# A relational-attention kernel: two near tiles in every group of edges instead of two and one in turn

### What does this kernel compute?

```python
# N = 6250 nodes, C = 64, E = 200000 edges sorted by dst, R = 50 relations
def agg(emb):                                    # L0, two hops
    h = concat([emb[head], emb[tail]]) @ fc_w.T + fc_b
    e = leaky(sum(h * relation_emb[edge_type], -1), 0.2)
    w = segment_softmax(e, head)
    return segment_sum(emb[tail] * w, head) + emb
for _ in range(2):
    emb = agg(emb); emb = emb / max(norm(emb), EPS)
x = layernorm(x + emb)
# L1: weight = GRU cell over FLAT = 4096 (w_ih, w_hh: 12288 x 4096)
out = relu(segment_sum((x @ weight)[row] * norm, col))   # with self loops
x = layernorm(x + out)
```

### What does the change do?

Every group now has two near tiles, over two and over three blocks, and two gathers. `near_tiles`, `near_width` and `per_land`, which depended on the group's parity, are gone. GpSimd's wait on `x_rdy` before a middle gather is gone with the middle gather. TensorE's first blocks come from one word for each group (three numbers) instead of one for two groups (five numbers). In the preparation eight columns of near records are gathered instead of six, and the arithmetic that finds the tiles' places is shorter.

```diff
-def pipelined(eng, n, body, table=None, top=0, link=None, each=2):
+def pipelined(eng, n, body, table=None, top=0, link=None, each=1):
...
-    NEAR_COLS = 6
+    NEAR_COLS = 8
+    NEAR = 2
...
-                        (pe_words, 2, (behind(group_first, 1, 2), behind(group_block, 2, 2), behind(group_first, 0, 2),
-                                       behind(group_block, 1, 2), first_b[0:1, :])),
+                        (pe_words, 1, (behind(group_first, 1, 1), behind(group_block, 2, 1), behind(first_b, 1, 1))),
...
-                def near_tiles(u):
-
-                    return 2 - u % 2
...
                         def head_rows(g, u):
...
-                            n = near_width(u) * P
+                            n = (GW + GW_B) * P
...
-                                for k in range(near_tiles(g), KT):
+                                for k in range(NEAR, KT):
                                     if k == KT - 1:
                                         wait_tick(pool, tick, p_turned, g0 + g - 6)
-                                    elif k > near_tiles(g):
-                                        wait_tick(pool, tick, x_rdy, g0 + g - 2)
...
                                 parts = [(0, 0, GW, first + w * GW)]
-                                if near_tiles(u) == 2:
-                                    parts.append((1, GW, GW_B, first_late + w * GW_B))
+                                parts.append((1, GW, GW_B, first_late + w * GW_B))
...
-                                gather(i - 1, (u - 1) % 8, (u - 1) % 2, number(0), number(2) if near_tiles(u - 1) == 2 else None)
+                                gather(i - 1, (u - 1) % 8, (u - 1) % 2, number(0), number(2))
...
-                                n = near_tiles(v)
+                                n = NEAR
                                 act.activation(rows[:, v, 0:n, 0:TW], ps_t[:, 0:n * TW].rearrange("p (k w) -> p k w", k=n), ACT.Copy
...
-                                    n = near_width(u)
+                                    n = GW + GW_B
                                     dve.tensor_scalar(hot_near[:, u % 2, 0:n].rearrange("p b e -> p (b e)"), code_wide[:, u % 8, 0:n * P],
```

More of the change, by code:

```diff
@@ L81, in blocks_from @@
     words = -(-n // each)
-    at = i0 // each if isinstance(i0, int) else i0 >> (each // 2)
+    at = i0 if each == 1 else i0 // each if isinstance(i0, int) else i0 >> (each // 2)
     _, v = eng.bass.values_load_multi_w_load_instructions(
         table[0:1, ds(at, words)], engines=(eng.engine,), min_val=0, max_val=2 ** 30 - 1,
-        skip_runtime_bounds_check_because="a word holds four numbers of six bits")
+        skip_runtime_bounds_check_because="a word holds at most five numbers of six bits")
     def number(u, field):
@@ L240, in gnn_kernel @@
         a_split = sb("a_split", [P, NB, 3, R], BF16)
-        row_all = sb("row_all", [P, max(PLACES, LIST_COLS + 3 * NW)], I32)
+        row_all = sb("row_all", [P, max(PLACES, LIST_COLS + NW)], I32)
         tick = sem("tick")
@@ L402, in gnn_kernel @@
             tile_c = sb1("tile_c", [P, 8])
-            tile_w = sb1("tile_w", [P, 5, CHUNKS + NEAR_COLS])
+            tile_w = sb1("tile_w", [P, 3, CHUNKS + NEAR_COLS])
             tile_g = sb1("tile_g", [P, 3, CHUNKS + NEAR_COLS])
-            tile_h = sb1("tile_h", [P, 3, CHUNKS + NEAR_COLS])
-            tile_i = sb1("tile_i", [P, 3, CHUNKS + NEAR_COLS], I32)
             group_up = sb1("group_up", [P, NB])
@@ L461, in gnn_kernel @@
             SLOT_COLS = CHUNKS + NEAR_COLS
-            behind, behind_n = (sort_b.bitcast(F32)[:, j * SLOT_COLS * NB:(j + 1) * SLOT_COLS * NB]
+            behind, behind_n = (arena.bitcast(F32)[:, SORT + j * SLOT_COLS * NB:SORT + (j + 1) * SLOT_COLS * NB]
                                 .rearrange("p (c b) -> p c b", b=NB) for j in range(2))
-            assert 2 * SLOT_COLS * NB <= SORT
+            assert 2 * SLOT_COLS * NB <= SORT + ES
             assert 3 * OCTS <= ES and 2 * SORT + ES + PLACES <= ARENA and TD <= SORT
@@ L917, in _ @@
                 link(dve.tensor_scalar(tile_k[:, 1:2], part_i[:], 2, None, ALU.logical_shift_right))
-                k_f, q_f, odd_f, is_a, is_b, is_r, low, tmp1 = (tile_c[:, j:j + 1] for j in range(8))
+                k_f, q_f, by_group, by_count, extra = (tile_c[:, j:j + 1] for j in range(5))
                 link.mark(dve.tensor_copy(k_f, tile_k[:, 0:1]))
@@ L922, in _ @@
                 link.sync()
[L923 to L936, removed]
+                link.mark(dve.tensor_scalar(by_group, k_f, float(NEAR), 1.0, ALU.is_ge, ALU.add))
+                link(dve.tensor_scalar(by_count, k_f, float(NEAR), None, ALU.min))
+                link(dve.tensor_tensor(extra, k_f, by_count, ALU.subtract))
+                for j, v in enumerate((by_group, by_count, extra)):
                     link.mark(dve.tensor_copy(tile_w[:, j, 0:CHUNKS], v.broadcast_to([P, CHUNKS])))
-                link.mark(dve.memset(tile_w[:, 0, CHUNKS:CHUNKS + 4], 1.0))
-                link.mark(dve.memset(tile_w[:, 1:3, CHUNKS + 4:], 1.0))
+                link.mark(dve.memset(tile_w[:, 0, CHUNKS:], 1.0))
+                link.mark(dve.memset(tile_w[:, 1, CHUNKS + 4:], 1.0))
                 group_no = tile_g[:, 0]
@@ L942, in _ @@
                 link.mark(dve.tensor_scalar(group_no[:, CHUNKS:CHUNKS + 4], iota_f[:, 0:4], float(GN), part_f[:], ALU.mult, ALU.add))
-                link(dve.tensor_scalar(group_no[:, CHUNKS + 4:], iota_f[:, 0:2], float(GN), part_f[:], ALU.mult, ALU.add))
-                link.mark(dve.tensor_scalar(group_no[:, CHUNKS + 4:], group_no[:, CHUNKS + 4:], 2.0, None, ALU.mult))
+                link.mark(dve.tensor_scalar(group_no[:, CHUNKS + 4:], iota_f[:, 0:4], float(GN), part_f[:], ALU.mult, ALU.add))
                 link.mark(dve.tensor_tensor(group_up[:, 0:NB - 1], n_groups[:, 1:NB], n_groups[:, 0:NB - 1], ALU.subtract))
@@ L955, in _ @@
                 link(dve.tensor_scalar(tile_g[:, 2], tile_g[:, 2], n_groups[:, 0:1], None, ALU.add))
[L956 to L971, removed]
+                link(dve.tensor_tensor(tile_g[:, 0], tile_g[:, 0], tile_g[:, 1], ALU.subtract))
+                link.mark(dve.tensor_tensor(tile_g[:, 0], tile_g[:, 0], tile_w[:, 0], ALU.mult))
+                link.mark(dve.tensor_tensor(tile_g[:, 2], tile_g[:, 2], tile_w[:, 1], ALU.mult))
+                link.mark(dve.scalar_tensor_tensor(out=tile_g[:, 1], in0=tile_g[:, 1], scalar=float(KT), in1=tile_w[:, 2],
                                                    op0=ALU.mult, op1=ALU.add))
                 link.sync()
-                link(dve.tensor_tensor(tile_g[:, 0], tile_g[:, 0], tile_h[:, 0], ALU.add))
+                link(dve.tensor_tensor(tile_g[:, 0], tile_g[:, 0], tile_g[:, 2], ALU.add))
                 link(dve.tensor_tensor(tile_g[:, 0], tile_g[:, 0], tile_g[:, 1], ALU.add))
@@ L1022, in gnn_kernel @@
         zero_t = sb("zero_t", [P, P], BF16)
-        first_b = sb("first_b", [P, NG // 2 + 4], I32)
+        first_b = sb("first_b", [P, BLOCK_LEAD + NG + 8], I32)
         group_first = sb("group_first", [P, BLOCK_LEAD + NG + 8], I32)
@@ L1026, in gnn_kernel @@
         NW = NG // 2 + 4
-        pe_words, act_words = (row_all[0:1, LC * P + j * NW:LC * P + (j + 1) * NW] for j in range(2))
+        act_words, pe_words = row_all[0:1, LC * P:LC * P + NW], first_b[0:1, 0:NG + 8]
         n_near = sb("n_near", [P, 1], I32)
@@ L1052, in gnn_kernel @@
             lo_rows = sb2("lo_rows", [P, CHUNKS, 2, P], BF16)
-            words_i = sb2("words_i", [1, NG // 2 + 4], I32)
+            words_i = sb2("words_i", [1, NG + 8], I32)
+            near_rows_b = sb2("near_rows_b", [GN, 4, GW_B, P], BF16)
             limit = sb2("limit", [P, 2])
@@ L1067, in gnn_kernel @@
             at += 2 * GW * P
-            near_rows_b = arena.bitcast(BF16)[0:GN, 2 * at:2 * at + 2 * GW_B * P].rearrange("p (c w e) -> p c w e", c=2, w=GW_B)
-            at += GW_B * P
             assert at <= ARENA
@@ L1077, in gnn_kernel @@
             ps_tile = ph.enter_context(nc.psum_tensor("ps_tile", [P, 2, 4 * P], F32))
-            ps_first = ph.enter_context(nc.psum_tensor("ps_first", [P, 2, 512], F32))
+            ps_first = ph.enter_context(nc.psum_tensor("ps_first", [P, 3, 512], F32))
             ps_block = ph.enter_context(nc.psum_tensor("ps_block", [P, 512], F32))
@@ L1092, in _ @@
                              ).then_inc(list_st, 16)
-                sp.dma_start(code_d.rearrange("(g v) e -> g v e", v=2)[:, 0, GW * P:].rearrange("(c p) e -> p c e", p=GN),
-                             near_rows_b.rearrange("p c w e -> p c (w e)")).then_inc(list_st, 16)
+                sp.dma_start(code_d[:, GW * P:].rearrange("(c p) e -> p c e", p=GN), near_rows_b[:].rearrange("p c w e -> p c (w e)")
+                             ).then_inc(list_st, 16)
                 sp.wait_ge(list_st, 48)
@@ L1128, in _ @@
                                  ident_f[0:GN, 0:GN])
```

(14 more changed lines are left out.)

### Where does the old version spend its time?

How to read it: one execution, slowest core, us unless ns; L and a number is a source line. 1 busy time by engine, 2 the same in 40 slices (tenths; PEclk the granted TensorE clock), 3 DMA queues, 4 the chain that set the end, 5 groups by cost and what they waited for, 6 DMA issues and landing times. The chain is left out here.

```text
span 5180.2 us, 194597 instructions
## 1 busy us (share of the span) xinstructions
PE 4109.0 (79%) x51067; PEld 3323.5 (64%) x51068; DVE 3702.9 (71%) x11149; ACT 2328.4 (45%) x5659; POOL 3222.7 (62%) x3241
## 2 busy tenths in 40 slices
PE   3666666629999999999769999999999478888884
PEld 0001111119999999999759999999999356666663
DVE  7988488647777777777767777777777545555555
ACT  6201000016666666666546666666666112222221
POOL 0055677537777777777447777777777077777774
PEclk7667888759999999999979999999999588898997
DMA  7999999936666666566456666666666133333332
GB/s 267 421 413 412 418 419 418 412 86 164 158 159 159 158 161 160 159 159 159 78 147 160 158 160 159 160 160 158 159 160 152 21 68 69 69 69 69 69 69 47
DMA packets 502231, 935.41 MB, mean 181 GB/s; under 512 B 153044, under 2 KB 301965, under 8 KB 452977
## 3 DMA queue, kind: packets, MB, share of 16 engines
q1 hardware_dynamic: 397729, 759.23, 46.3%
q0 software_dynamic: 103328, 174.55, 14.8%
q10 hardware_dynamic: 1072, 0.31, 0.0%
HBM read 917.50 MB, written 14.15 MB: 180 GB/s over the span
## 5 line engine op out<-in xcount | busy, mean ns | idle before, releaser
L1525 POOL DMA_INDIRECT rows<-tab_d,stage_idx x2040 | 1963.4, 962 | 923.5 <-issue 378.6
L1593 PE MATMUL ps_g<-rows,prob 128*128 128x65 f32 x6528 | 863.0, 275 | 189.1 <-issue 148.0
L1593 PEld LDWEIGHTS ps_g<-rows,prob 128*128 128x128 f32 x6528 | 791.9, 191 | 270.0 <-issue 270.0
L1908 POOL DMA_INDIRECT tab<-y_d,stage_src x768 | 732.4, 954 | 369.4 <-issue 168.9
L1619 ACT ACTIVATE prob<-ps_p 128x512 f32<-128x512 f32 x816 | 487.4, 597 | 868.6 <-PE ps_p L1572 767.0
L596 PE MATMUL ps_gate<-ring,h_sb 128*1 128x512 f32 x3072 | 548.7, 798 | 390.0 <-DMA ring<-w_ih 193.8
L1555 PE MATMUL ps_t<-tab,hot_near 128*128 x5712 | 834.5, 286 | 13.7 <-DVE hot_near L1709 11.7
L1555 PEld LDWEIGHTS ps_t<-tab,hot_near 128*128 128x128 f32 x5712 | 707.5, 193 | 23.7 <-issue 14.4
L1682 DVE CUSTOM_DVE_ANT_0 masked<-lower,ps_s,m_old 128x512 f32<-128x512 bf16 x816 | 610.0, 748 | 139.1 <-DVE x_sum L1673 95.0
L533 POOL DMA_INDIRECT rec_d<-arena,row_all x294 | 350.6, 1193 | 463.6 <-PE ps_gate L596 412.8
L2000 DVE TENSOR_SCALAR to_node<-wins_list,row_all 128x384 bf16<-128x384 bf16 x864 | 290.9, 341 | 461.9 <-PE ps_all L1949 432.1
(11 more groups left out here) (477 smaller groups left out, 6531.6 us busy)
## 6 DMA issues: line engine op xcount, KB each, us to landing
arena<-lo_d SPq DMA_DIRECT2D x816, 256.0 KB
ring<-w_ih SPq DMA_DIRECT2D x192, 1024.0 KB, 8.8
ring<-w_hh SPq DMA_DIRECT2D x192, 1024.0 KB, 8.7
arena<-code_d SPq DMA_DIRECT2D x408, 160.0 KB
rows<-tab_d,stage_idx POOLq DMA_INDIRECT x2040
arena<-list_lo_d SPq DMA_DIRECT2D x216, 128.0 KB
arena<-code_d SPq DMA_DIRECT2D x408, 64.0 KB
tab<-y_d,stage_src POOLq DMA_INDIRECT x768
```

What stands on the lines that cost most here:

```text
L1525: pool.indirect_dma_start(out=rows[:, h * 4 + g, k, :], out_offset=None, in_=tab_d[hop], in_offset=bass.IndirectOffsetOnAxis(ap=stage_idx[ ...
L1593: mm = pe.matmul(ps_g[:, p, 0:C + 1], lhsT=prob[:, p, k * P:(k + 1) * P], rhs=rows[:, u, k, 0:C + 1], start=(k == 0), stop=(k == KT - 1))
L1908: pool.indirect_dma_start(out=rows[:, g, k].rearrange("p j c -> p (j c)"), out_offset=None, in_=y_d, in_offset=bass.IndirectOffsetOnAxis(a ...
```

### How long did it take before?

| | |
|---|---|
| median of 3 runs | 5191.8 us |
| profiled execution, time / span | 5182.06 us / 5180.2 us |
| mean granted TensorE clock | 0.901 |
| busy: PE / PEld / DVE / ACT / POOL | 4109.0 / 3323.5 / 3702.9 / 2328.4 / 3222.7 us |
| first hop's loop | from about 1137 us to about 2500 us |
| both hops' near products (L1555) | 5712 f32 passes, from 1143.8 to 4022.5 us |
| both hops' gathers (L1525) | 2040, 1963.4 us busy, mean 962 ns |

### What happened to the run time?

Change in run time: +1.8%.

The changed kernel took 5287.22 us (median of 8 runs, 5284.1 to 5292.31) against 5190.87 us (median of 8, 5188.37 to 5196.15): a ratio of 1.0185, 95% interval 1.0174 to 1.0196, so 96 us slower. The profiled execution has a span of 5284.1 us against 5180.2.

A forecast was written before the change was run, and what follows sets the result against it. TensorE was taken to bound the hops: 0.75 to 0.8 us a round for products plus 0.15 for words, together 0.95 in 102 rounds, 97 us, and about 3 us in preparation; 5191.8 + 100 gives about 5290 us, range 5245 to 5345.

The forecast's parts named there:

- TensorE sets the pace in the hops, not GpSimd or VectorE: In both hops TensorE is busy 93.31 of 100 us, VectorE 78.71, GpSimd 70.17; TensorE mostly waits for neither.
- Only the excess over the idle time costs: Odd groups: 0.34 us idle after narrow products pays for part; bodies go from 3.13 to 3.38 us, three a round.
- 0.67 us for six passes: TensorE's near products in odd groups go from 4 passes in 0.53 us to 10 in 1.20 us, 0.67 us more.
- The fourth odd body, behind the round's head, is already as long: In each round of eight groups only three odd bodies grow by 0.25 us; the fourth is already about as long.
- Eight words at the head cost 0.15 us a round: Round's head, TensorE idle about 1 us: reading eight words instead of four adds 0.15 us, a guess bounded by that idle.
- The preparation costs about 3 us: Preparation before the hops: two more gathered columns, less shorter arithmetic, lose about 3 us.
- 80 for the products: Three more f32 block products per odd group in the hops: 0.75 to 0.8 us a round, in 102 rounds.
- The way to the other side: Head's 1 us is late gathers and vanishes: 0.29 us less a round, about 5165 us; faster by over 0.2%: chance 0.08.

### Why the prediction held, and which of its terms were off

The main cause of the 96 us is TensorE's work: three more f32 block products in every second group, on the engine that already set the pace of both hops. It was shown from both sides. With the three products alone added to the kernel before, the time rose by 83 us (ratio 1.0163, 1.0147 to 1.0178); with them alone left out of the changed kernel, 76 of its 96 us were gone.

**TensorE sets the pace in the hops, not GpSimd or VectorE: right.** The prediction read this from 93.31 us busy of 100 at the full granted clock, against 78.71 and 70.17. With all gathers but those of each hop's first round dropped from the kernel before, the time fell by only 18 us of 5188, and what shortened the heads of the rounds there was arithmetic on TensorE that fell away with them. In the changed kernel GpSimd's saved 419 us became idle time, most of it spent waiting for TensorE. The Trainium skill, Perfetto Trace Analysis, section Identifying the Most-Contended Engine, advises judging how close TensorE is to its limit by its arithmetic throughput and the busy share of its weight loads, as the busy share of its matmuls misleads. Here the share of the weight loads went from 90.17 to 96.53 us of 100, and most of the missing 9.8 us before were the idle times that paid for part of the change.

**Only the excess over the idle time costs: right, but the prediction didn't say what the idle time was.** TensorE's work on one group is called a body, and eight make a round of the loop. The prediction said that a body that ends in the two products of one near tile, 3.13 us with 0.34 us of idle time, would become one of 3.38 us, and this in three bodies of each round. They did, within 0.01 us. With one product added instead of three the body stayed at 3.12 us and the hops took 2883.6 us, where they had taken 2884.2; the product's 0.22 us in 408 groups would be 90. The reason stands in ScalarE's rows. TensorE turns the probabilities of a group, ScalarE copies them (0.60 us), and the sums of the next body need the copy; the near products stand between the turning and these sums. In the kernel before, between 1200 and 4100 us, the sums start 0.07 us after the copy ends in 297 of 398 odd bodies, and 0.2 to 0.25 us after it in 100 more, which stand behind a round's head; with one product added it is the same. In the changed kernel the near products end last:

```profile
2031.98 0.60 ACT L1579 ACTIVATE prob<-ps_p 128x512 f32<-128x512 f32 x1 [0.98 <-PE ps_p L1532]
```

```profile
2032.90 0.97 PEld L1553 LDWEIGHTS ps_g<-rows,prob 128*128 128x128 f32 x8
```

The copy ends at 2032.58, and the sums start 0.32 us later, directly behind the last near product. So products put at this place fill a wait for ScalarE; had the idle time been a delay behind the last product, whatever its length, they would have cost their full length. The prediction took that it could be filled without giving a reason, and here that held. No run changed ScalarE's copy.

The work itself was somewhat overstated, at 0.67 us for six passes, from 1.20 less 0.53 us: the weight loads of the next body start 0.08 us before the row of the ten passes, 1.20 us long, ends, so the work is 3.38 - (3.13 - 0.34) = 0.59 us. That number wasn't used in the sum.

**The fourth odd body, behind the round's head, is already as long: right.** It took 3.36 us, of which 0.58 us idle, and 3.37 after (2022.78 to 2026.15). The row of the kernel before:

```profile
2012.81 0.97 PEld L1593 LDWEIGHTS ps_g<-rows,prob 128*128 128x128 f32 x8 [0.58 <-issue]
```

**Eight words at the head cost 0.15 us a round: nearly the right net size, by luck.** The prediction called it a guess. Two of its parts were off. Loading eight words took 592 ns and loading four 332 ns in the kernel before, so the words alone cost 0.26 us a round; with four read instead of eight the changed kernel's mean round was 0.27 us shorter. But from the kernel before to the changed one the idle time at the head grew by only 0.11 us in the mean (0.94 to 1.06), as TensorE's sequencer now comes to the end of the round sooner: from the first near product of the last group to the end of the inner loop's branch it needs 0.64 us instead of 0.76, and another 0.02 us less from there to the loading. That these 0.14 us come from the simpler unpacking of one word for each group fits the change, but no run isolates it. With four words read the changed kernel's head idled 0.79 us, 0.15 us less than that of the kernel before with as many, so the saving doesn't hang on the number of words. Nor is it the three products: with them alone added the head idled 0.92 us, 0.02 us less than before. The net cost of the head is 12 us where 15 was predicted.

**The preparation costs about 3 us: too small.** It cost 7 us. From the preparation's first transpose to the first product of the hops it took 7.2 us more in the traces (1064.52 to 1137.89 us before, 1068.52 to 1149.09 after), and in all four traces with the old preparation this stretch is 73.2 to 73.4 us, in all three with the new one 80.3 to 80.6. The change gathers eight columns of near records instead of six here and shortens the arithmetic; which of its parts costs the 7 us wasn't isolated. The first transpose itself came 4 us later in the changed kernel's trace, but it lies between 1064.1 and 1068.5 us in the four traces with the old preparation and between 1068.5 and 1070.3 in the three with the new one, so most of that can be scatter.

**The sum.** Predicted: 80 for the products, 15 for the words, 3 for the preparation. Measured apart: 76 to 83 for the products (77 by the mean round), 12 for the head as a whole, and 7 for the preparation, together 96. The total of 96 us was met because the products, the largest term, were right, while the smaller ones were 3 us too large and 4 us too small. Each of the runs' ratios is uncertain by some 7 us, so terms under 10 us are known only through the traces.

**The way to the other side**, late gathers behind the idle time at the head, is refuted: without gathers the head still idled 0.79 to 0.88 us, and the rows of TensorE's own sequencer account for it.

### What carries over to other kernels?

Before work is moved from a slack engine to the one that sets the pace, look for idle time on the latter at that very place, and find what it waits for: what fits before the awaited thing arrives is free, and here one of three products was. "Issue" in a row means that the profile names no releaser, not that there was none; look at the rows of the engines whose results the next instruction reads. Count in whole bodies, from the start of one operation to the next start of the same, since the lengths in the rows overlap. An engine relieved of a fifth of its work off the path gave nothing back here, it only waited longer, GpSimd for TensorE's sums. And a run that takes work out may take instructions out of the critical engine too, as the one without gathers did.

### What did the runs show of the hardware?

- TensorE's idle time of 0.34 us behind four passes, put down to "issue", ends 0.07 us after ScalarE's copy of the turned probabilities does. With six passes the sums start at the same distance from the copy, with ten the passes end later than it.
- At the head of a round TensorE idles 0.94 us in the mean, and there its sequencer's rows are the cause that shows: behind the last near product it is still at the end of the loop, then loads the words (332 ns for four, 592 ns for eight, so 65 ns for each word more), then computes the count to wait for. The Trainium skill, Advanced Engine Details and Errata, section Sequencer and Instruction Queues, describes this order of things: engine instructions are queued, control instructions are executed by the sequencer itself. Its section Control Flow Timing gives about 108 ns for a compare-and-branch. This trace has medians of 79 ns at the inner loop of the kernel before and 230 ns at the loop over the rounds, and the measurement decides (minimum, median, maximum in ns):

```profile
L1545 PEldq COMPARE_BRANCH  x816: 76/79/101, 1144.7 to 4022.2; - x164
L112 PEldq COMPARE_BRANCH  x100: 73/230/262, 1190.2 to 4018.9; - x100
```

- With nearly all gathers left out the share of the DMA engines fell from 0.60 to 0.45 and GpSimd was idle, and TensorE's bodies kept their lengths: 3.12 to 3.14 and 3.36 to 3.38 us, as before. So within the bodies neither slowed TensorE measurably. Of the 18 us that this run took less, some 8 lie at the beginnings and ends of the hops; what made them is open.
